# Routing products earlier, base products in the router's waits, and two subtractions on GpSimd

## The edit

- ScalarE issues the load of W, Bm, w_gate and the scalings ahead of that of A.
- TensorE begins with the transposes, four more products of zeros (FILL_UP) and the router's fold; the adapters' products follow. base(0) stands between the second half's adapter products, base(1) between the logits and their transposes, base(4) ahead of the ranks (base(2) before).
- The turned W is copied by VectorE, not ScalarE. ScalarE's copies are reordered, and the second half of x is rounded in two pieces.
- The lo parts of W and Bm, and those of expert 0's first two pieces (1024 and 1792 columns), are subtracted by GpSimd, ahead of its sends, and no longer by VectorE.

```diff
--- before.py
+++ after.py
@@ -57,6 +57,7 @@
 GU_BANKS = 4
 HBUFS = 3
 WARM_UP = 11
+FILL_UP = 4
 
 DIRECT = 2
 SENT = SLOTS - DIRECT
@@ -249,6 +250,7 @@
         consts_ready = sem("consts_ready")
         pk_hi_ready = sem("pk_hi_ready")
         pk_lo_ready = sem("pk_lo_ready")
+        cond_lo_ready = sem("cond_lo_ready")
         x_hi_ready = sem("x_hi_ready")
         x_lo_ready = sem("x_lo_ready")
         xa_done = sem("xa_done")
@@ -491,6 +493,14 @@
                     out=xs_dram[:, :], out_offset=bass.IndirectOffsetOnAxis(ap=pos_i[:, j:j + 1], axis=0),
                     in_=c_rows[:, t, :], in_offset=None).then_inc(c_sent[t // FIRST_TILES], 16)
 
+            cond = slice(PK_W, PK_G)
+            pool.wait_ge(pk_hi_ready, 2)
+            nc.gpsimd.tensor_tensor(pk_lo[:, cond], pack[:, cond], as_f32(pk_hi[:, cond]),
+                                    ALU.subtract).then_inc(cond_lo_ready, 1)
+            for k in range(2):
+                pool.wait_ge(whi_ready, k + 1)
+                low(0, k).then_inc(raw_free[k], 1)
+
             pool.wait_ge(pos_ready, 1)
             pool.wait_ge(slots_zeroed, 16)
             for n in range(EARLY_SENDS):
@@ -573,8 +583,8 @@
 
         @block.scalar
         def _(act):
+            act.dma_start(pack[:, PK_W:], pack_dram[:, PK_W:]).then_inc(pack_in, 16)
             act.dma_start(pack[:, 0:PK_W], pack_dram[:, 0:PK_W]).then_inc(pack_a_in, 16)
-            act.dma_start(pack[:, PK_W:], pack_dram[:, PK_W:]).then_inc(pack_in, 16)
             act.dma_start(idx[:, :], idx_dram[:, :]).then_inc(idx_in, 16)
             nc.scalar.preload_act_table(ACT.Silu)
 
@@ -597,27 +607,27 @@
                 act.dma_start(c_dram.rearrange("(h p t) d -> p h t d", h=HALVES, p=P)[:, h, at:at + 2, :],
                               c_rows[:, 2 * b:2 * b + 2, :]).then_inc(c_stored, 16)
 
+            act.wait_ge(x_in[0], 16)
+            copy(x_hi[:, 0, 0:HALF], x[:, 0, 0:HALF]).then_inc(x_hi_ready, 1)
             act.wait_ge(pack_a_in, 16)
             copy(pk_hi[:, 0:PK_W], pack[:, 0:PK_W]).then_inc(pk_hi_ready, 1)
-            for kc in range(KC):
-                act.wait_ge(x_in[kc], 16)
-                copy(x_hi[:, kc, 0:HALF], x[:, kc, 0:HALF]).then_inc(x_hi_ready, 1)
-            act.wait_ge(x_in[2], 16)
-            copy(x_hi[:, :, HALF:], x[:, :, HALF:]).then_inc(x_hi_ready, 1)
-            act.wait_ge(turned, 1)
-            copy(w_t[:, :, :, :].rearrange("p a b c -> p (a b c)"), xt[:, :]).then_inc(turned_out, 1)
             act.wait_ge(turned, 2)
             copy(b_t[:, :, :].rearrange("p a b -> p (a b)"), gu[3][:, 0:DIM]).then_inc(turned_out, 1)
+            act.wait_ge(x_in[1], 16)
+            copy(x_hi[:, 1, 0:HALF], x[:, 1, 0:HALF]).then_inc(x_hi_ready, 1)
+            act.wait_ge(pack_in, 16)
+            copy(pk_hi[:, PK_W:], pack[:, PK_W:PK_G]).then_inc(pk_hi_ready, 1)
+            act.wait_ge(x_in[2], 16)
+            for kc in range(KC):
+                copy(x_hi[:, kc, HALF:], x[:, kc, HALF:]).then_inc(x_hi_ready, 1)
+            act.wait_ge(g_done, 1)
+            act.wait_ge(zeros_ready, 2)
+            copy(g_both[:, :, 0:EXPERTS], g_at.rearrange("p (c e) -> p c e", e=EXPERTS)).then_inc(g_hi_ready, 1)
             act.wait_ge(xa_masked, 1)
             copy(xa_hi[0][:, :], xa[0][:, :]).then_inc(xa_hi_ready, 1)
             expert_hi(0, 0)
-            act.wait_ge(g_done, 1)
-            act.wait_ge(zeros_ready, 2)
-            copy(g_both[:, :, 0:EXPERTS], g_at.rearrange("p (c e) -> p c e", e=EXPERTS)).then_inc(g_hi_ready, 1)
             act.wait_ge(xa_masked, 2)
             copy(xa_hi[1][:, :], xa[1][:, :]).then_inc(xa_hi_ready, 1)
-            act.wait_ge(pack_in, 16)
-            copy(pk_hi[:, PK_W:], pack[:, PK_W:PK_G]).then_inc(pk_hi_ready, 1)
             for h in range(HALVES):
                 act.wait_ge(logits_made, h + 1)
                 copy(logits[:, tok_of(h)], logits_at[h]).then_inc(logits_out, 1)
@@ -714,9 +724,9 @@
                 steps[0] += 1
                 ins.then_inc(dve_step, 1)
 
-            def pk_lo_part(cols, count):
-                dve.wait_ge(pk_hi_ready, count)
-                nc.vector.tensor_tensor(pk_lo[:, cols], pack[:, cols], as_f32(pk_hi[:, cols]),
+            def adapters_lo_part():
+                dve.wait_ge(pk_hi_ready, 1)
+                nc.vector.tensor_tensor(pk_lo[:, 0:PK_W], pack[:, 0:PK_W], as_f32(pk_hi[:, 0:PK_W]),
                                         ALU.subtract).then_inc(pk_lo_ready, 1)
 
             def x_lo_part(kc, tok, count):
@@ -739,13 +749,9 @@
                 nc.vector.tensor_tensor(xa_lo[h][:, :], xa[h][:, :], as_f32(xa_hi[h][:, :]),
                                         ALU.subtract).then_inc(xa_lo_ready, 1)
 
-
-            def first_lo(half):
-                cols = slice(half * ITEM_COLS, (half + 1) * ITEM_COLS)
-                dve.wait_ge(whi_ready, 1)
-                return nc.vector.tensor_tensor(lo_part(0, cols), raw[:, cols], as_f32(hi_part(0, cols)), ALU.subtract)
-
-            pk_lo_part(slice(0, PK_W), 1)
+            dve.wait_ge(turned, 1)
+            nc.vector.tensor_copy(w_t[:, :, :, :].rearrange("p a b c -> p (a b c)"), xt[:, :]).then_inc(turned_out, 1)
+            adapters_lo_part()
             for kc in range(KC):
                 x_lo_part(kc, slice(0, HALF), kc + 1)
             dve.wait_ge(consts_ready, 1)
@@ -756,17 +762,15 @@
             dve.wait_ge(pack_in, 16)
             chain(nc.vector.tensor_scalar(adapter_mask[:, :], idx_f[:, :], adapter_f[:, :],
                                           pack[:, PK_S:PK_S + 1], ALU.is_equal, ALU.mult))
+            x_lo_part(0, slice(HALF, TOKENS), KC + 1)
             mask_part(0)
-            x_lo_part(slice(0, KC), slice(HALF, TOKENS), KC + 1)
-            xa_lo_part(0)
+            x_lo_part(1, slice(HALF, TOKENS), KC + 2)
             dve.wait_ge(g_hi_ready, 1)
             nc.vector.tensor_tensor(g_both[:, :, EXPERTS:2 * EXPERTS], g_at.rearrange("p (c e) -> p c e", e=EXPERTS),
                                     as_f32(g_both[:, :, 0:EXPERTS]), ALU.subtract).then_inc(g_lo_ready, 1)
+            xa_lo_part(0)
             mask_part(1)
-            first_lo(0)
             xa_lo_part(1)
-            pk_lo_part(slice(PK_W, PK_G), 2)
-            first_lo(1).then_inc(raw_free[0], 1)
 
             def full(i):
                 return rt[:, i, :]
@@ -971,10 +975,9 @@
                                             rs[:, total, :].unsqueeze(1).broadcast_to([P, TOP, TILES]),
                                             ALU.mult).then_inc(weight_ready, 1)
 
-            expert_lo(0, 1).then_inc(raw_free[1], 1)
-            expert_lo(0, 2)
             slot_lo(0)
             tokens_of_rows()
+            expert_lo(0, 2)
             expert_tail_lo(0).then_inc(w_ready, 1)
             second_lo(0)
             for i in range(ITEMS + 2):
@@ -1034,7 +1037,7 @@
                 tok = tok_of(h)
                 for kc in range(KC):
                     w_h, w_l = small(PK_A, P, P, kc)
-                    pe.wait_ge(x_hi_ready, kc + 1 if h == 0 else KC + 1)
+                    pe.wait_ge(x_hi_ready, h * KC + kc + 1)
                     if h == kc == 0:
                         pe.wait_ge(pk_hi_ready, 1)
                     nc.tensor.matmul(ht[h][:, :], w_h, x_hi[:, kc, tok], start=kc == 0, stop=False)
@@ -1045,7 +1048,7 @@
             def adapters_lo(h):
                 tok = tok_of(h)
                 for kc in range(KC):
-                    pe.wait_ge(x_lo_ready, kc + 1 if h == 0 else KC + 1)
+                    pe.wait_ge(x_lo_ready, h * KC + kc + 1)
                     last = nc.tensor.matmul(ht[h][:, :], small(PK_A, P, P, kc)[0], x_lo[:, kc, tok],
                                             start=False, stop=kc == KC - 1)
                 last.then_inc(xa_done, 1)
@@ -1112,11 +1115,22 @@
                                                ident[0:2 * EXPERTS, 0:2 * EXPERTS])
                 return last
 
+            def conditioned(b, first=0):
+                for t in (2 * b, 2 * b + 1)[first:]:
+                    base(t)
+                for t in (2 * b, 2 * b + 1):
+                    last = low_rank(t)
+                last.then_inc(c_done, 1)
+
+            turn_small()
+            for _ in range(FILL_UP):
+                nc.tensor.matmul(ya[:, :], zeros[:, :], wide_zeros, start=True, stop=True)
+            router_of_x()
             adapters_hi(0)
             adapters_lo(0)
-            turn_small()
             adapters_hi(1)
-            router_of_x()
+            pe.wait_ge(cond_lo_ready, 1)
+            base(0)
             adapters_lo(1)
             pe.wait_ge(g_lo_ready, 1)
             for h in range(HALVES):
@@ -1124,19 +1138,12 @@
             for h in range(HALVES):
                 pe.wait_ge(xa_lo_ready, h + 1)
                 logits_of_xa(h).then_inc(logits_made, 1)
+            base(1)
             turn_logits(0)
             turn_logits(1).then_inc(logits_done, 1)
-
```

(18 more changed lines are left out.)

## The program it belongs to

```python
# cond: 1024 tokens of 256 features; per batch of 32 tokens one low-rank adapter (8 of them, rank 16)
H = einsum('btd,od->bto', x, W)
xa = einsum('btd,brd->btr', x, A[adapter_idx])
c = H + einsum('btr,bor->bto', xa, Bm[adapter_idx]) * scalings[adapter_idx]
# ffn: 8 experts, hidden 704, top 2
router_logits = c @ w_gate.T
routing_weights = softmax_integer(router_logits)      # rounds logits * 128 to whole numbers
top_w, top_i = top_k(routing_weights, 2);  top_w /= top_w.sum(-1)
out = sum over e of combine[:, e] * ((silu(c @ w1[e].T) * (c @ w3[e].T)) @ w2[e].T)
return x + out
```

## Baseline

| what | value |
|---|---|
| kernel before, median of 3 | 205.96 us |
| the profiled execution's own time | 205.21 us |
| its span in the trace | 203.1 us |
| PE busy | 193.8 us (95%) |
| DVE / ACT / POOL busy | 106.3 / 82.8 / 134.8 us |
| chain that ended last, PE / DMA / POOL / ACT | 70 / 11 / 7 / 4% |
| most of the 16 sends (L490), on POOL | 0.96 us each, 0.30 between |
| PE busy from 57.5 to 190 us | 132.23 of 132.50 us |

### One profiled run, no edit

One profiled execution on the slowest core, in us unless ns is written; L12 is line 12 of the kernel. 1 busy time (PEld: TensorE's weight loads), 2 busy tenths in 40 slices (PEclk: granted clock), 3 DMA queues, 4 the chain that ended last, 5 costly groups with the idle time before them and its releaser, 6 DMA issues.

```text
span 203.1 us, 3875 instructions
## 1 busy us (share of the span) xinstructions
PE 193.8 (95%) x1209; PEld 170.3 (84%) x1209; DVE 106.3 (52%) x307; ACT 82.8 (41%) x224; POOL 134.8 (66%) x115
## 2 busy tenths in 40 slices
PE   7699999599999999999999999999999999999992
PEld 6487998488878998899889988998889888988871
DVE  0568899684433544355434533453666344434483
ACT  2457484268663333243324332333234323432560
POOL 8300088787899976999999999999343474016600
PEclk9889999999999999999999999999999999999999
DMA  5999994399769993437516527300511121000915
GB/s 135 399 360 341 318 401 173 102 334 400 306 200 324 348 355 122 129 67 247 164 39 221 171 84 209 127 29 26 207 55 65 42 74 58 26 29 26 349 68 208
DMA packets 21634, 37.25 MB, mean 183 GB/s; under 512 B 2416, under 2 KB 14960, under 8 KB 21488
## 3 DMA queue, kind: packets, MB, share of 16 engines
q1 hardware_dynamic: 18080, 30.15, 44.6%
q0 software_dynamic: 1984, 5.25, 7.0%
q10 hardware_dynamic: 1552, 1.61, 2.4%
HBM read 25.45 MB, written 11.54 MB: 182 GB/s over the span
## 4 chain that ended last, share of the span: by engine, by line
PE 70%; DMA 11%; POOL 7%; ACT 4%; issue 3%; DVE 2%; SPq 0%; ACTq 0%; DVEq 0%; POOLq 0%
PE gu L1202 23%; PE gu L1211 11%; PE ya L1239 6%; PE ht L1218 6%; POOL slot_rows L490 6%; PE ya L1240 5%; PE ya L1241 5%; DMA x<-x_t 3%; DMA cond_rows<-c_rows 3%; DMA rows<-expert_rows 2%; ACT w_all L582 2%; PE xt L1182 2%; POOL rows L473 2%; PE gu L1084 2%; DMA slot_rows<-c_rows,pos_i 1%
## 5 line engine op out<-in xcount | busy, mean ns | idle before, releaser
L1202 PE MATMUL gu<-w_all,xs_hi 128*128 (+2 forms) x276 | 70.6, 377 | 0.3 <-issue 0.3
L902 DVE TENSOR_TENSOR hid<-gu,sg 128x256 f32<-128x256 f32 x46 | 19.5, 424 | 63.2 <-ACT sg L640 63.2
L1202 PEld LDWEIGHTS gu<-w_all,xs_hi 128*128 128x128 f32 x276 | 46.8, 188 | 4.8 <-issue 0.7
L479 POOL TENSOR_TENSOR w_all<-raw,w_all 128x1024 fp32r<-128x1024 f32 (+2 forms) x15 | 46.8, 3130 | 0.1
L640 ACT ACTIVATE sg<-gu 128x256 f32<-128x256 f32 x46 | 17.7, 384 | 70.8 <-PE gu L1211 70.8
L1211 PE MATMUL gu<-w_all,xs_lo 128*128 (+1 forms) x138 | 40.6, 375 | 0.0
L1239 PE MATMUL ya<-w_all,h_hi 128*128 (+1 forms) x115 | 38.4, 334 | 0.3 <-DVE h_lo L917 0.3
L509 POOL DMA_INDIRECT expert_rows<-rows,dst_i x21 | 20.6, 982 | 25.7 <-DVE rows L923 11.1
L490 POOL DMA_INDIRECT slot_rows<-c_rows,pos_i x16 | 19.4, 1213 | 23.3 <-DVE pos_i L825 18.7
L1240 PE MATMUL ya<-w_all,h_hi 128*128 (+1 forms) x115 | 32.6, 283 | 0.0
L1241 PE MATMUL ya<-w_all,h_lo 128*128 (+1 forms) x115 | 32.3, 281 | 0.0
(11 more groups left out here) (191 smaller groups left out, 268.3 us busy)
## 6 DMA issues: line engine op xcount, KB each, us to landing
raw<-expert_weights SPq DMA_DIRECT2D x6, 896.0 KB, 5.2
raw<-expert_weights SPq DMA_DIRECT2D x6, 640.0 KB, 5.5
raw<-expert_weights SPq DMA_DIRECT2D x6, 512.0 KB, 6.0
slot_rows<-zeros SPq DMA_DIRECT2D x1, 2432.0 KB, 16.4
expert_rows<-zeros SPq DMA_DIRECT2D x1, 2048.0 KB, 13.3
rows<-expert_rows SPq DMA_DIRECT2D x4, 512.0 KB, 5.3
rows<-slot_rows SPq DMA_DIRECT2D x1, 1152.0 KB, 7.8
cond_rows<-c_rows ACTq DMA_DIRECT2D x4, 256.0 KB, 6.0
```

What stands on the lines that cost most here:

```text
L479: return nc.gpsimd.tensor_tensor(lo_part(e, cols), from_raw(e)[:, cols], as_f32(hi_part(e, cols)), ALU.subtract)
L902: nc.vector.tensor_tensor(hid[i % HBUFS][:, :].rearrange("p (a b) -> p a b", b=P), bank[:, :].rearrange("p (a k b) -> p a k b", k=2, b=P)[ ...
L1202: nc.tensor.matmul(out, stay_hi[:, kc * P:(kc + 1) * P], moving(at, part + first + kc * P, n), start=kc == 0 and part == HI_COLS, stop=False)
```

## A guess before measuring

Bound in turn by TensorE (to expert 0's first slot), the gathers and GpSimd's row sends; 0.4 + 2.75 - 0.4, about 2.7 us, all passed to the end: 203.3 us, range 202.0 to 205.0.

## Measured

Run time went up by 2.4%.

| | kernel before | changed kernel |
|---|---|---|
| median, 10 runs each | 205.52 us | 211.09 us |
| lowest and highest | 203.69, 206.70 | 208.60, 212.39 |
| ratio, 95% interval | | 1.0245 (1.0188 to 1.0301) |
| profiled execution, its span | 205.21, 203.1 us | 211.82, 209.7 us |

The change makes the kernel 2.45% slower, where 1.3% faster was forecast. The ratios leave out executions in a slower state (over 1.5% above the fastest of the same kernel), so they need not be the quotients of the medians. The profiled execution of the changed kernel is one of its longer ones (mean granted clock 0.977; executions at 0.998 and 1.0 spanned 207.1 and 206.6 us), so the places where it loses are read from it, and sizes of the whole from the ratios.

A forecast was written before the change was run, and what follows sets the result against it.

The forecast's parts named there:

- GpSimd's own new subtractions (about 2 + 2.4 + 4 us) fit before its first send at 25.49: On GpSimd ahead of its sends: the three added subtractions finish before the first send, adding nothing to the forecast sum.
- the other side's time: Slower end: big pack piece late, clock falls, GpSimd still subtracting at the positions, sends 2 to 3 us later; 207.2 us, 0.06.
- The 2.75 us of the held send: GpSimd's line: a send took 3.71 us, not 0.96, beside VectorE's subtractions; moving them frees 2.75, perhaps 0.4 put back.
- The clock: TensorE, half clock in 8.8 to 12.2 us: transposes and fold fill its idle stretch; 1.5 us back if the clock stays up.
- 0.4 earlier: Positions from the router: only 0.4 us earlier, since more base products stand ahead of the ranks.
- I had said 2.5: Start of slot 0's selection on TensorE: 2.5 us earlier than in the kernel before.
- 1 us earlier: The router's logits: about 1 us earlier than in the kernel before.

## Looking back

### Why the prediction was wrong

**The main cause.** The subtractions that the change put on GpSimd held up VectorE, on which the router's chain of short dependent operations runs, and so everything behind it came late. In the changed kernel GpSimd's 4.03 us subtraction began at 21.26 us, and the chain's operation that began at 21.37 took 3.97 us where its twin took 0.20; another, 2.39 us long, stretched a subtraction on the way to the logits from 0.69 to 1.94 us. With all three subtractions put back on VectorE and every other edit kept, the kernel takes 204.26 us against 204.22 of the kernel before. And with only the 4 us one (expert 0's second piece, 1792 columns) moved to GpSimd in the kernel before, it takes 208.39 us, 1.73% more.

**The step that failed: "GpSimd's own new subtractions (about 2 + 2.4 + 4 us) fit before its first send at 25.49", and so cost nothing in the sum.** They do fit there: the last ended at 25.29 us, before even the old first send at 25.49. I priced them by GpSimd's own timetable and left out what they do to VectorE: beside them its instructions took 1.66 instead of 0.17 us, 1.94 instead of 0.69 and 3.97 instead of 0.20. A row that pointed to it was in my hand: I counted 2.75 us for a send that stood beside a VectorE subtraction (3.71 us instead of 0.96) as a gain, and did not ask whether it holds the other way round. The 4 us instruction beside a chain of dependent 0.2 us operations cost nearly its whole length, 3.77 us, once.

The Trainium skill ("SBUF — State Buffer", Who interferes with whom) has it in one sentence: "Issue order, not op shape, decides who blocks." By that, the traces agree: with the second piece moved to GpSimd in the kernel before, the link that began 0.09 us ahead of GpSimd's subtraction kept its 0.20 us, and the next took 3.95.

**Why the other side's time was too low.** I named GpSimd still subtracting when the positions are there as the danger and put it at 207.2 us, without a sum, with a chance of 0.06 for slower. The danger was one step earlier, with the positions themselves late: they came 5.77 us later (30.77 instead of 25.00), the last send 4.99 us later, the end 5.57 us later by the medians (about 5.0 by the ratio).

**The 2.75 us of the held send: gone as forecast, but not collected.** In the kernel before a send took 3.71 us instead of 0.96 beside VectorE's two long subtractions; I counted the 2.75 us between as won when these moved away. In the changed kernel the five early sends take 0.96 to 1.30 us each. But GpSimd then stood 1.83 us for the source rows, which come behind the conditioned rows and the selection, 6.07 us late. What sets the start of the gathers had changed, from GpSimd's own line to TensorE's.

**The clock: it rose as forecast, with no gain in the end.** I forecast 1.5 us from moving the transposes and the fold into TensorE's early gap. The granted clock in 8.8 to 12.2 us did go from 0.51 to 1.00. With the GpSimd work taken back, so that only the reordering was left, the positions came 0.57 us later than before (I had said 0.4 earlier: the added base products stand ahead of the ranks, for which VectorE waited 0.98 us, not 0.36), the selection began 1.57 us earlier (25.82; I had said 2.5), the last send was issued 1.23 us earlier and TensorE resumed 0.99 us earlier (57.18) in the profiled execution; yet the ratio was 1.0003 (0.9939 to 1.0068). The half clock that was to be won back was not there in every execution of the old order. Three of seven other executions of the kernel before were granted 1.00 on average and spanned 201.8 to 202.0 us. And the traces of two kernels that keep the old order up to 18 us show 0.63 in 8.8 to 12.2 us (the second piece on GpSimd) and 1.00 (two copies added on GpSimd). The latter, at full clock, began the router's chain at 17.48 us; the reordered kernel with its subtractions back on VectorE, also at full clock, began it at 18.34. So in these two executions the new order was 0.86 us later, not 1 us earlier. Each is a single execution, and that this explains all of the missing microsecond was not shown.

**What stays open.** How the 2.45% divides. By the middle values the first and the second piece cost 1.2 to 1.3% each, though the first held VectorE for only 1.25 us and the second for 3.77. With the second piece alone back on VectorE the ratio was 1.0119, with an interval from 1.0051 (1.0 us) to 1.0187 (3.8 us), so a cost of the first piece near its 1.25 us is not excluded. The two traces with and without the first piece on GpSimd have the positions 1.19 us and the last send 1.33 us apart, which fits that size. The trace with it showed more behind that: the last send landed after 4.51 us instead of 2.40, TensorE stood 3.43 us and went on at 0.55 of its clock for the next 6. But that execution took 211.19 us where the other three of the same kernel took 206.46 to 207.91, so this is no measure of the kernel. The other landing of 4.5 us, with TensorE's second wait filled with products of zeros, is likewise from the longest of four executions. Landings in the other six traces took 2.4 to 3.1 us; what makes them long was not found. The DMA engines were busy 19% and 25% of 57.5 to 62 us there, so a full load on them is not the reason.

### What to carry to other kernels

Before moving elementwise work to an idle GpSimd, look at what VectorE runs in the same microseconds: if that is a chain of short dependent operations on SBUF, one long GpSimd instruction can stop it for nearly its full length (3.97 us beside 4.03 here), however idle GpSimd was. Where a row shows one engine held by the other, ask whether it holds in the other direction too. Where such work has to be on GpSimd, put it where VectorE's held instruction has time to spare: the 1.85 us subtraction of W and Bm stretched a cast from 0.17 to 1.60 us, and with it alone on GpSimd the ratio was 0.9998 (0.9971 to 1.0025). Cutting the long ones into shorter instructions would be the next thing to try; this was not tried here.

### What the runs showed of the hardware that was not expected

- VectorE is held by GpSimd for one-input copies as for subtractions (1.60 and 1.45 us beside two copies of 1.68), and a cast of 32 columns is held too (1.66 us instead of 0.17). Not held were a TENSOR_REDUCE that started inside a copy (0.22 us), a cast of one column that started at 10.14 us inside the 1.85 us subtraction of the changed kernel (0.15 us), and VectorE's product of a PSUM tile with an SBUF tile: 0.42 us at 66.06, 70.53 and 72.86 us of the kernel before, inside GpSimd's subtractions from 63.93 to 73.22.
- The other way round, an indirect DMA issued by GpSimd is held by a plain two-input fp32 subtraction on VectorE: 2.30 us beside one of 2.00, 1.77 beside one of 1.47, 3.71 beside two of 3.41 in sum, 0.96 otherwise, each ending 0.84 to 0.85 us behind VectorE.
- A wait of TensorE can cost again through the clock: after 3.00 us of standing, the granted clock was 0.50 for 5.5 us, and products of 256 columns started every 0.21 us instead of every 0.12. Filling that wait kept the clock at 1.00 and moved the last send 2.57 us forward, but in the profiled execution a later wait grew from 0.42 to 2.16 us, the clock averaged 0.93 in the 25 us around it, and the kernel was no faster (210.80 us against 211.09).
- The mean granted clock varies between executions of one kernel: 0.98 to 1.00 in seven of the kernel before, spans 201.8 to 204.0 us. The stretch of 3.4 us that one profile shows at 0.51 stood at 0.63 and at 1.00 in traces of two kernels that do the same up to there.
